# Attention scores as pairs of 64-row matmuls, with the keys stored once

### Which function is being tuned?

```python
# x: (16, 2048, 1024); 8 heads, key size 64, value size 128
h = layernorm(x)
q = (h @ Mq).reshape(B, 8, 2048, 64)
k = (h @ Mk).reshape(B, 8, 2048, 64)
v = (h @ Mv).reshape(B, 8, 2048, 128)
scores = einsum('bhik,bhjk->bhij', q, k) * 0.125
w = softmax(scores, axis=2)            # over i, the queries
x = x + einsum('bhij,bhjv->bhiv', w, v).reshape(B, 2048, 1024)
...
x = x + ffn(layernorm(x))              # dense layer and routed low-rank layers
```

### What was edited?

The keys are copied once, into `kn`. One turn `f = 2p + ihf` now handles one half of the queries for two key tiles: the even one from partitions 0 to 63 into `ps_a`, the odd one from partitions 64 to 127 into `ps_b`, in four matmuls that contract 64 rows each. The output tiles follow the scores at another distance, and the pairs of sums and of value columns are numbered to suit.

```diff
-                for jt in range(16):
-                    if jt >= 4:
-                        out_tile(ib, h, jt - 4)
-                    lhs_c = (jt // 4) * 256 + (jt % 2) * 128
-                    kz = kzE if (jt // 2) % 2 == 0 else kzO
+                for p in range(8):
+                    lhs_c = (p // 2) * 256 + (p % 2) * 128
                     for ihf in range(2):
-                        n = 32 * g + 2 * jt + ihf
-                        if jt == 0:
-                            e.wait_ge(sm["q_out"], 2 * g + ihf + 1)
-                        if n % 32 == 0:
+                        f = 2 * p + ihf
+                        if p == 0:
                             e.wait_ge(sm["q_out"], 2 * g + 2)
-                        elif n % 32 > 1:
-                            e.wait_ge(sm["e_done"], n - 1)
-                        pbuf = (ps_a, ps_b)[ihf]
                         for half in range(2):
-                            mm = e.matmul(pbuf[:, half * 512:(half + 1) * 512],
-                                          kz[:, lhs_c:lhs_c + 128],
-                                          qdup[:, ihf * 1024 + half * 512:
-                                               ihf * 1024 + (half + 1) * 512],
-                                          start=True, stop=True)
-                        mm.then_inc(sm["s_full"], 1)
-                        if h > 0 and jt < 2:
-                            v_unit(ib, h, jt, ihf)
-                for j in range(12, 16):
+                            for par, pbuf in enumerate((ps_a, ps_b)):
+                                if f > 0 and half == 0:
+                                    e.wait_ge(sm["e_done"], 32 * g + 2 * (f - 1) + par + 1)
+                                rows = slice(64 * par, 64 * par + 64)
+                                mm = e.matmul(pbuf[:, half * 512:(half + 1) * 512],
+                                              kn[rows, lhs_c:lhs_c + 128],
+                                              qdup[rows, ihf * 1024 + half * 512:
+                                                   ihf * 1024 + (half + 1) * 512],
+                                              start=True, stop=True)
+                                if half == 1:
+                                    mm.then_inc(sm["s_full"], 1)
+                        if h > 0 and p < 2:
+                            v_unit(ib, h, p, ihf)
+                        if p >= 2:
+                            out_tile(ib, h, 2 * (p - 1) + ihf)
+                        elif p == 1 and ihf == 1:
+                            out_tile(ib, h, 0)
+                            out_tile(ib, h, 1)
+                for j in range(14, 16):
                     out_tile(ib, h, j)
...
             def k_copy(g):
                 e.wait_ge(sm["k_full"], g + 1)
-                for ot in range(4):
-                    e.tensor_copy(kzE[0:64, ot * 256:(ot + 1) * 256],
-                                  ps_b[0:64, ot * 256:(ot + 1) * 256])
-                    kc = e.tensor_copy(kzO[64:128, ot * 256:(ot + 1) * 256],
-                                       ps_b[64:128, ot * 256:(ot + 1) * 256])
-                kc.then_inc(sm["k_out"], 1)
+                e.tensor_copy(kn[:], ps_b[:]).then_inc(sm["k_out"], 1)
...
             def head(g):
-                for jt in range(16):
-                    for ihf in range(2):
-                        e.wait_ge(sm["s_full"], 32 * g + 2 * jt + ihf + 1)
-                        e.activation(ET[jt % 4][:, ihf * 1024:(ihf + 1) * 1024],
-                                     (ps_a, ps_b)[ihf][:], AF.Exp, bias=0.0, scale=SCALE,
-                                     accum_out=spart[:, 2 * jt + ihf:2 * jt + ihf + 1]
+                for f in range(16):
+                    p, ihf = f // 2, f % 2
+                    for par in range(2):
+                        e.wait_ge(sm["s_full"], 32 * g + 2 * f + par + 1)
+                        e.activation(ET[(2 * p + par) % 4][:, ihf * 1024:(ihf + 1) * 1024],
+                                     (ps_a, ps_b)[par][:], AF.Exp, bias=0.0, scale=SCALE,
+                                     accum_out=spart[:, 2 * f + par:2 * f + par + 1]
                                      ).then_inc(sm["e_done"], 1)
```

More of the change, by code:

```diff
@@ L132, in build_program @@
         tinyb = S("tinyb", [128, 1], F32)
-        kzE = S("kzE0", [128, 1024], BF16)
-        kzO = S("kzO0", [128, 1024], BF16)
+        kn = S("kn0", [128, 1024], BF16)
         m_b = S("m_b", [128, C], BF16)
@@ L353, in out_tile @@
                     e.wait_ge(sm["vs_done"], 8 * g + j // 2 + 1)
-                vcol = (j % 2) * 1024 + (j // 2) * 128
+                vcol = ((j // 2) % 2) * 1024 + (j // 4) * 256 + (j % 2) * 128
                 for s in range(4):
@@ L560, in k_copy @@
                 e.wait_ge(sm["k_full"], g + 1)
-                for ot in range(4):
-                    e.tensor_copy(kzE[0:64, ot * 256:(ot + 1) * 256],
-                                  ps_b[0:64, ot * 256:(ot + 1) * 256])
-                    kc = e.tensor_copy(kzO[64:128, ot * 256:(ot + 1) * 256],
-                                       ps_b[64:128, ot * 256:(ot + 1) * 256])
-                kc.then_inc(sm["k_out"], 1)
+                e.tensor_copy(kn[:], ps_b[:]).then_inc(sm["k_out"], 1)
             def v_scale(g, bj):
                 e.wait_ge(sm["e_done"], 32 * g + 4 * (bj + 1))
-                e.tensor_tensor(ssum[:, 2 * bj:2 * bj + 2], spart[:, 4 * bj:4 * bj + 4:2],
-                                spart[:, 4 * bj + 1:4 * bj + 4:2], op=ALU.add).then_inc(
+                e.tensor_tensor(ssum[:, 2 * bj:2 * bj + 2], spart[:, 4 * bj:4 * bj + 2],
+                                spart[:, 4 * bj + 2:4 * bj + 4], op=ALU.add).then_inc(
                                     sm["sum_done"], 1)
@@ L577, in v_scale @@
                 e.wait_ge(sm["rec_done"], 8 * g + bj + 1)
+                vc = (bj % 2) * 1024 + (bj // 2) * 256
                 e.tensor_tensor(
-                    bass.AP(projT, 2048 + bj * 128, [[2 * C, 128], [1024, 2], [1, 128]]),
-                    bass.AP(projT, bj * 128, [[2 * C, 128], [1024, 2], [1, 128]]),
+                    vs[:, vc:vc + 256].rearrange("p (a b) -> p a b", b=128),
+                    vh[:, vc:vc + 256].rearrange("p (a b) -> p a b", b=128),
                     srec[:, 2 * bj:2 * bj + 2].unsqueeze(2).broadcast_to([128, 2, 128]),
@@ L692, in dve_program @@
             e.memset(epsb[:], LN_EPS)
-            e.memset(kzE[64:128, :], 0.0)
-            e.memset(kzO[0:64, :], 0.0)
             e.memset(tinyb[:], 1e-30).then_inc(sm["const_set"], 1)
```

### What does the profiler show before the change?

One profiled execution on the slowest core, in us unless ns is written; L12 is line 12 of the kernel. 1 busy time (PEld: TensorE's weight loads), 2 busy tenths in 40 slices (PEclk: granted clock), 3 DMA queues, 4 the chain that ended last, 5 costly groups with the idle time before them and its releaser, 6 DMA issues.

```text
span 1441.6 us, 15504 instructions; the slowest of 8 cores (1437.6 to 1441.6 us)
## 1 busy us (share of the span) xinstructions
PE 1141.2 (79%) x5286; PEld 537.5 (37%) x5371; DVE 490.9 (34%) x846; ACT 568.4 (39%) x1078; POOL 155.3 (11%) x159
## 2 busy tenths in 40 slices
PE   5658788988888888648986698788888878885597
PEld 2232434434343443213433343434344343431243
DVE  1191323223231332455325622323133232328332
ACT  0109263671845458110001267184545818440100
POOL 6400011002002000220134000200200020020200
PEclk9889999999999999888999999999999999998699
DMA  9920000000000000000731000000000000000013
GB/s 228 207 36 1 0 1 1 1 0 1 1 0 1 1 1 1 0 1 0 277 145 45 1 1 1 1 1 1 1 0 1 1 1 1 0 1 0 0 74 160
DMA packets 4173, 43.10 MB, mean 30 GB/s; under 512 B 898, under 2 KB 1154, under 8 KB 1538
## 3 DMA queue, kind: packets, MB, share of 16 engines
q1 hardware_dynamic: 2738, 33.69, 6.4%
q0 software_dynamic: 1360, 8.43, 3.5%
HBM read 33.76 MB, written 16.78 MB: 35 GB/s over the span
## 4 chain that ended last, share of the span: by engine, by line
PE 52%; DVE 18%; ACT 17%; issue 7%; DMA 3%; POOL 1%; another core or an unknown queue 0%; DVEq 0%; ACTq 0%; POOLq 0%; SPq 0%
ACT s_ET L724 17%; PE ps_o L356 8%; PE ps_o L341 7%; DVE s_hT L547 5%; PE ps_b L384 5%; PE ps_a L384 5%; PE ps_a L487 4%; PE ps_a L275 4%; PE ps_a L261 4%; PE ps_b L261 4%; PE ps_b L487 4%; PE ps_b L328 3%; DVE s_hT L551 3%; DMA s_xT<-x 3%; DVE s_kzE L562 2%
## 5 line engine op out<-in xcount | busy, mean ns | idle before, releaser
L724 ACT ACTIVATE s_ET<-ps_a 128x1024 bf16<-128x1024 f32 x256 | 261.9, 1023 | 318.0 <-PE ps_a L384 306.6
L724 ACT ACTIVATE s_ET<-ps_b 128x1024 bf16<-128x1024 f32 x256 | 260.4, 1017 | 29.7 <-PE ps_b L384 29.2
L356 PE MATMUL ps_o<-s_ET,s_projT 128*128 128x512 bf16 x994 | 255.6, 378 | 15.1 <-DVE s_projT L578 13.5
L227 POOL TENSOR_TENSOR s_xsq<-s_xT 128x512 bf16<-128x512 f32 x128 | 132.5, 1044 | 1102.2 <-DVE s_xT L604 971.6
L356 PEld LDWEIGHTS ps_o<-s_ET,s_projT 128*128 128x128 bf16 x1024 | 98.0, 97 | 139.1 <-issue 22.1
L570 DVE TENSOR_TENSOR s_ssum<-s_spart 128x2 f32<-128x2 f32 x128 | 20.4, 160 | 369.3 <-ACT s_ET L724 369.3
L714 ACT ACTIVATE s_lns<-s_lns,s_epsb 128x512 f32<-128x512 f32 x16 | 11.5, 722 | 301.1 <-DVE s_lns L538 301.1
L275 PE MATMUL ps_a<-s_hT,s_wqd 128*128 128x256 bf16 x960 | 116.3, 282 | 14.8 <-DVE s_lns L538 13.9
L275 PEld LDWEIGHTS ps_a<-s_hT,s_wqd 128*128 128x128 bf16 x960 | 96.7, 101 | 35.4 <-issue 19.9
L341 PE MATMUL ps_o<-s_wv,s_hT 128*128 128x512 bf16 x448 | 105.8, 379 | 0.0
L261 PE MATMUL ps_a<-s_xT,s_onesm 128*128 128x512 f32 x128 | 75.5, 676 | 36.9 <-DMA s_onesm<-onesm 16.7
(11 more groups left out here) (121 smaller groups left out, 1011.2 us busy)
## 6 DMA issues: line engine op xcount, KB each, us to landing
s_xT<-x SPq DMA_DIRECT2D x8, 2048.0 KB, 10.5
y<-s_xT SPq DMA_DIRECT2D x8, 2048.0 KB, 6.6
s_wqd<-wqd POOLq DMA_DIRECT2D x1, 2048.0 KB, 32.9
s_wv<-wv POOLq DMA_DIRECT2D x1, 2048.0 KB, 59.8
s_wwt<-wwt POOLq DMA_DIRECT2D x1, 2048.0 KB, 71.3
s_wk<-wk POOLq DMA_DIRECT2D x1, 1024.0 KB, 44.5
s_wp<-wp POOLq DMA_DIRECT2D x1, 512.0 KB, 74.3
s_wdp<-wdp POOLq DMA_DIRECT2D x1, 256.0 KB, 75.1
```

The source lines that it names most:

```text
L227: e.tensor_tensor(xsq[n_sq % 2][:], v, v, op=ALU.mult).then_inc(sm["sq_done"], 1)
L356: om = e.matmul(ps_o[:, s * 512:(s + 1) * 512], vs[:, vcol:vcol + 128], ET[j % 4][:, s * 512:(s + 1) * 512], start=(j == 0), stop=(j == 15))
L724: e.activation(ET[jt % 4][:, ihf * 1024:(ihf + 1) * 1024], (ps_a, ps_b)[ihf][:], AF.Exp, bias=0.0, scale=SCALE, accum_out=spart[:, 2 * jt ...
```

### How fast was the old version?

| | before |
|---|---|
| median of 3 runs | 1443.64 us (lowest 1442.84) |
| the profiled execution's own time | 1443.29 us |
| its span on the slowest core | 1441.6 us |
| PE (TensorE matmul) busy | 1141.2 us, 79% |
| PEld (TensorE weight load) busy | 537.5 us |
| ACT (ScalarE) busy | 568.4 us, 39% |
| DVE (VectorE) busy | 490.9 us, 34% |
| exponentials (line 724), 512 of them | 261.9 + 260.4 us, mean 1.02 us |
| score matmuls (line 384), mean | 0.38 us |
| granted TensorE clock, mean of that core | 0.945 |

### What happened to the run time?

Change in run time: +12.3%.

The kernel became slower: the ratio of its time to that of the kernel before is 1.123, with a 95% interval from 1.1204 to 1.1255. The median of four runs was 1632.63 us against 1443.28 us; that median holds disturbed runs, which the ratio leaves out, and the undisturbed runs took 1620.1 to 1621.0 us.

A forecast was written before the change was run, and what follows sets the result against it. The prediction took ScalarE's exponentials to set the pace, with both buffers refilled only once ScalarE had run dry. It summed 1444 + 115 + 50 to about 1608 us, range 1560 to 1660.

The forecast's parts named there:

- The turn: In a head's score loop: two exponentials would take about 2.87 us, 7.2 us more a head, 115 over 16.
- The hand-overs: In each score turn: 1.25 us from the second exponential's start to the matmul it releases; next exponential 0.49 to 0.70 later.
- the refill's second matmul: In each score turn: a matmul of 0.38 us, starting 0 to 0.21 us later, precedes the next exponential by 0.11.
- That fewer score columns buy little: In the score loop: halving the score matmuls' columns buys little, as they mostly run under exponentials of the other buffer.
- The long turn: In 14 heads, output tiles 0 and 1 ahead of the next scores: 6.5 us instead of 2.87, 3.6 more, or 50 us.
- The sum: Whole kernel: 1444 us before, plus 115 for the turns and 50 for the second stall, about 1608 us.
- a lower clock: On the emptier TensorE: a lower clock may be granted; given as a reason for the range 1560 to 1660 us.

### Why was the prediction right, and which terms were off?

- **The main cause.** The kernel slowed by 12.3% from two causes of like size. The first is the order of the score matmuls. In the order a, b, a, b the second half of one score buffer stands in TensorE's queue behind a matmul that waits for the other buffer's exponential, so only the first half of one buffer is refilled under an exponential, and ScalarE runs dry once in every turn of two exponentials: it idles 0.63 us, and a turn takes 2.75 us where two exponentials took 2.0 to 2.24 before. Its idle time before exponentials grew from 348 to 504 us while the span grew by 177. With the outputs and value matmuls put back where they were, but not the order, the turn stayed at 2.75 us and the kernel at 1.087 of its time before; with the order put back as well it came to 1.012. That 7.5%, about 108 us, is the order's own price. The second cause is the new distance of the outputs: an output tile now follows its scores by one pair of key tiles instead of two, and TensorE stands still for values that were scaled just before. With the order a, a, b, b on both sides it costs 1.083 - 1.012, or 7.1%, together with the new place of the value matmuls, which no run parts from it. The two causes overlap, as said below, so these prices do not add up to 12.3%.
- **The turn.** The prediction forecast 2.87 us a turn from one exponential, the hand-over to TensorE and the hand-over back. It measured 2.75. The hand-overs were right (1.25 us from the start of the second exponential to the first matmul). For the start of the refill's second matmul it took the middle of 0 to 0.21 us after the first; it was the lower end, as the two 64-row matmuls of a pair started within 0.01 us of each other. With zero-padded 128-row keys in the same order the lag was 0.22 us and the turn 2.96.
- **That fewer score columns buy little.** This held. The pairs and the single key copy saved 48 us against the 128-row form in the same order, but only because in that order the score matmuls stand on the path. In the order a, a, b, b, with the new distance of the outputs, the 64-row kernel (1.0828) was slightly slower than the 128-row one (1.0761).
- **The long turn.** In 14 heads output tiles 0 and 1 stand ahead of the fifth turn's scores and wait for values that were copied and scaled just before. The prediction made that turn 6.5 us, 3.6 more than a steady one. It was on the path and larger: in seven heads it took 6.8 us, 4.1 more than the steady 2.75; in the other seven, where the eight output matmuls started 0.43 us apart instead of 0.21, it took 8.3 to 8.5, up to 5.7 more.
- **A wait that the prediction did not name.** It counted the new distance of the outputs only once a head. In fact the first of every two output tiles waits 0.47 us for values that were scaled just before it. Under the order a, b, a, b this costs nothing, as TensorE then waits for the second exponential in any case. With the order a, a, b, b alone it sets the pace late in a head, two turns taking 4.98 us instead of 4.25; the long turn stays too, at 7.15 to 8.8 us, and the kernel at 1.083. The two causes thus cover each other: undoing the order alone gave back 4.0% of the time before, the distance alone 3.6%, and both together 11.1%.
- **The sum.** The loops were forecast to grow by 115 us for the turns and 50 for the long turn, 165 in all, and grew by 165 on the slowest core. That the two agree so closely is luck: at 2.75 us a turn, some 92 are the turns and 73 what the long turns cost beyond that. The first head of each sequence grew by 11.6 and 11.1 us, not 7, because it was compared with the 38.7 us of the other heads, while its own loop had taken 35.3 and 35.2.
- **What was left out.** The 24 us by which the stretch behind a head's last exponential grew are in no term; the prediction only allowed, in its range, for a lower clock. The lower clock is what it was: the last eight output matmuls of a head took about 3.5 us in most heads instead of 1.9. With some 1.6 us in each of the seven longest turns, slower matmuls cost about 35 of the 177 us by which the span grew. The 24 us, less some 12 saved elsewhere, put the time near 1620 instead of 1608.
- **The remaining 1.2%** with order and distance put back is not isolated by a run. The rows point at the changes between 64-row and 128-row matmuls: after the change the last score matmul of a turn starts at 518.95 us and the first output matmul at 519.26, 0.31 us later, where matmuls of one form follow each other in 0.21. The Trainium skill, TensorEngine Tiling (Array Packing), section "Key Properties", says that a change of the tiling mode drains TensorE; 0.31 against 0.21 us fits that, though no run shows the drain by itself.

### What carries over to other kernels?

Before matmuls of two buffers are interleaved to share the array, look at what each waits for: in one queue a wait for one buffer holds back the other buffer's work behind it, and most of the double buffering is gone while both buffers are still there. Keep the consumer's distance as well: here, an output that followed its score by one pair of key tiles instead of two waited for whatever was computed just before it. When one wait hides another, undo both before a part of a change is judged.

### What did the runs show of the hardware?

Two 64-row matmuls in the two halves of the array really run at the same time: 518.74 and 518.75 us were the starts of one pair, and each took as long (0.37 and 0.39 us) as a 128-row matmul (0.38). The Trainium skill, TensorE: Matmul & The Clock Gate, section "Part 3: Packing small matmuls — row/col tiling", says so of tiles in different row groups, with starts some 4 ns apart; the trace agrees to its hundredth of a microsecond. They did so even when queued one buffer after the other: in the kernel with the order a, a, b, b the first matmul on `ps_b` started at 559.71 us with the first on `ps_a`, and the second on `ps_a`, ahead of it in the queue, at 559.93. With 128-row matmuls in that order the trace has no such pair.

The granted clock fell in short stretches after a wait. Windows of one core after the change (stretch, its length, busy time of PE, PEld, DVE, ACT and POOL, granted clock as a share of full speed, DMA share, GB/s):

```profile
559.00:563.00 4.00, 3.98 (x19) 1.29 (x19) 1.23 (x1) 2.74 (x7) 0.00 (x0) 1.00 0.01 4
566.50:571.00 4.50, 4.15 (x13) 1.26 (x14) 0.87 (x4) 0.00 (x0) 0.00 (x0) 0.62 0.00 0
522.50:526.30 3.80, 3.55 (x8) 1.02 (x8) 0.09 (x1) 0.00 (x0) 0.00 (x0) 0.55 0.00 0
...
486.40:488.40 2.00, 1.96 (x10) 0.82 (x12) 0.59 (x2) 0.00 (x0) 0.00 (x0) 1.00 0.00 0
```

The first window holds value matmuls, at the upper level of 2.4 GHz. The second follows TensorE's wait of 2.34 us in front of output tiles 0 and 1, the third a wait of 2.25 us behind the last exponential of a head; both were largely at the lower level of 1.2 GHz, and eight output matmuls took about 3.55 us. The last window, in another head, holds the same eight matmuls on output tiles 0 and 1 behind the same wait of 2.34 us, and there they ran at the upper level, in 1.89 us. So it went in seven of this core's 14 heads with this wait, and in the other seven they were slow; what decides it the runs do not show. In the kernel before, and in the two with the old distance, the stretch behind the last exponential took 3.1 us in nearly all heads; after the change it took 4.6 to 4.8 in most. So a wait that is itself short can be paid a second time, in the matmuls behind it.
